# Expert blocks in two parts of the tokens, with routing of the last pair between the blocks

### What is the reference?

```python
x = x + conv(group_norm(x))           # softmax keys -> 7x7 filters of each image and channel
t = to_tokens(x)                      # (16, 256, 128)
q = tanh(ln(t))
t = t + softmax(q @ q.T / sqrt(128)) @ ln(t)
xf = ln(t).reshape(4096, 128)
probs = softmax(xf @ router_w + router_b)
topk_p, topk_i = top_k(probs, 2)
h = xf @ w1[e] + b1[e]                # for the two chosen experts e
gated = silu(h @ wg[e] + bg[e]) * (h @ wv[e] + bv[e])
t = t + sum(topk_p * (gated @ w2[e] + b2[e]))
```

### Which lines change?

The tokens are split after five of the eight pairs. Each part has its own table of rows and of results in DRAM, its own counts and its own list of blocks: 47 for the first part and 31 for the second. There are 12 rounds; the table of the first part is computed in rounds 9 to 11, and the blocks start behind round 11. The last pair's router, ranks and row scatter, and the second part's table, stand at given blocks of the block program. The blocks are fully written out, in a ring of 14; the gated transposes use one bank instead of two. The results of the first five pairs are loaded, added and stored while blocks of the second part run. The experts' weights are multiplied in rounds 1 to 8. In the rounds, the transposes of z stand ahead of the forward transform, the ranks are five products instead of 14, the scaling of the image (gbuf) and of the key probabilities (kprob) is done by ScalarE instead of VectorE, and a pair's first two row scatters are sent one round earlier.

```diff
-UNROLL = 12
-BLOCKS = -(-(2 * TOKENS // P + EXPERTS - 1) // UNROLL) * UNROLL
+SPLIT = 5
+HALVES = ((0, SPLIT), (SPLIT, PAIRS))
+COUNTS = tuple(2 * (end - begin) * PAIR_TOKENS // P + EXPERTS - 1 for begin, end in HALVES)
+BLOCKS = sum(COUNTS)
+RING = 14
...
-        rounds = PAIRS + STAGES - 1
+        rounds = PAIRS + STAGES - 3
+        LAST = PAIRS - 1
+        def base_at(e):
+            return e if e < SPLIT else e + 1
...
-        expert_rounds = [1, 2, 3, 4, 5, 6, PAIRS + 3, PAIRS + 4]
+        expert_rounds = list(range(1, EXPERTS + 1))
...
-                        pool.wait_ge(row_done, f + 1)
-                        pool.wait_ge(row2_done, f + 1)
-                        dispatch(f, range(0, TILES // 2))
+                        dispatch(f, range(1, TILES // 2))
...
+                        pool.wait_ge(row_done, e + 1)
+                        pool.wait_ge(row2_done, e + 1)
+                        dispatch(e, range(0, 1))
...
+                dispatch(LAST - 1, range(1, TILES))
+                def last_dispatch(t):
+                    pool.wait_ge(row_done, PAIRS)
+                    pool.wait_ge(row2_done, PAIRS)
+                    dispatch(LAST, range(t, t + 1))
+                experts["gpsimd"](pool, last_dispatch)
...
+                    if a is not None:
+                        act.wait_ge(krec_done, a + 1)
+                        after(act, pt_psum, a)
+                        act.activation(kprob[:, :], kexp[:, :], ACT.Copy, scale=krec[:, 0:1]).then_inc(kprob_done, 1)
...
+                        act.wait_ge(gn_bias_done, n + 1)
+                        after(act, keys_done, n - 1)
+                        after(act, gt_psum, n - 1)
+                        for s in range(2):
+                            last = act.activation(gbuf[:, n % 2, s * HW:(s + 1) * HW], xc[:, n % 2, s * HW:(s + 1) * HW], ACT.Identity,
+                                                  scale=gn_rstd[:, n % 2, s:s + 1], bias=gn_bias[:, n % 2, s:s + 1])
+                        last.then_inc(g_done, 1)
+                experts["scalar"](act, lambda: router_input(LAST), lambda: second_row(LAST), lambda: weights_exp(LAST))
...
+                def last_pair(j):
+                    if j == 2:
+                        rows_of(LAST)
+                    if j == 10:
+                        logits_of(LAST)
+                    if j == 11:
+                        best_of(LAST)
+                    if j == 12:
+                        best_index_of(LAST)
+                    if j == 13:
+                        chosen_of(LAST)
+                    if j == 14:
+                        either_of(LAST)
+                    if j == 16:
+                        exp_sum_of(LAST)
+                    if j == 17:
+                        exp_reciprocal_of(LAST)
+                    if j == 18:
+                        weights_of(LAST)
+                    if j == 19:
+                        positions_of(LAST)
+                    if j == 20:
+                        chosen_positions_of(LAST)
+                    if j == 21:
+                        slots_of(LAST)
+                    if j == 22:
+                        slot_indices_of(LAST)
+                    if j == 24:
+                        experts["tables"](dve, 1, 0)
+                    if j == 25:
+                        experts["tables"](dve, 1, 1)
+                    if j == 26:
+                        experts["tables"](dve, 1, 2)
+                    if j == 30:
+                        experts["table"](dve, 1)
...
+                        if e == LAST - 1:
+                            experts["table"](dve, 0)
...
-                    if e == PAIRS - 1:
-                        experts["tables"](dve)
+                    if e == SPLIT - 1:
+                        experts["tables"](dve, 0)
...
+                def ranks(i, e):
+                    bank = bank_t if e == LAST else bank_b
+                    if e == 0:
+                        pe.wait_ge(const_ready, 1)
+                    pe.wait_ge(either_done, e + 1)
+                    after(pe, fvar_done, through(i, B))
+                    place = bank[:, 64:64 + (TILES + 1) * EXPERTS].rearrange("p (t e) -> p t e", e=EXPERTS)
+                    pe.matmul(place, before[:, :], either[:, :, :], start=True, stop=False)
+                    for u in range(TILES):
+                        last = pe.matmul(place[:, u + 1:, :], ones[:, :], spread(either[:, u, :], 1, TILES - u),
+                                         start=False, stop=(u == TILES - 1))
+                    last.then_inc(rank_psum, 1)
+                def attention(i, d):
+                    pe.wait_ge(e_done, 4 * (d + 1))
+                    after(pe, t1_done, through(i, CC))
+                    after(pe, t2_done, d)
+                    for h in range(CHUNKS):
+                        for s in range(2):
+                            for k in range(CHUNKS):
+                                last = pe.matmul(bank_o[:, (h * 2 + s) * C:(h * 2 + s + 1) * C], e_attn[:, s, k, h * P:(h + 1) * P],
+                                                 z[:, d % 2, k * 2 + s, :], start=(k == 0), stop=(k == CHUNKS - 1))
+                    last.then_inc(attn_psum, 1)
...
+                    if d is not None and b is not None:
+                        features_of_z(i, d)
...
+                    if d is not None and c is None:
+                        attention(i, d)
...
+                    if i == rounds - 2:
+                        experts["table_columns"](pe, 0)
+                def last_pair(j):
+                    if j == 5:
+                        router_input(rounds, LAST)
+                    if j == 8:
+                        router(rounds, LAST)
+                    if j == 17:
+                        ranks(rounds, LAST)
+                    if j == 28:
+                        experts["table_columns"](pe, 1)
+                experts["tensor"](pe, last_pair)
...
+    y_second = [in_wgv[:, 0], in_wgv[:, 1], in_wgv[:, 2], in_wgv[:, 3], in_z[:, 0], in_z[:, 1], in_exp[:, 0], in_exp[:, 1]]
+    bank_k, bank_t, bank_b, bank_o, bank_s0, bank_s1, bank_d0, bank_d1 = banks
+    bank_x, bank_h, bank_g, bank_y = (bank_k, bank_d0), (bank_s0, bank_s1), bank_o, (bank_b, bank_d1)
...
+    def gpsimd(pool, last_dispatch):
+        for j in range(NB):
+            u = j % U
             pool.wait_ge(S["ys_done"], j + 1)
+            pool.indirect_dma_start(moe_dram[half_of(j)], bass.IndirectOffsetOnAxis(ap=xs[:, u, C + 1:C + 2].bitcast(U32), axis=0),
                                     ys[:, u, :], None, bounds_check=2 * TOKENS - 1, oob_is_err=False).then_inc(ys_sent[u], 16)
+            t, k = divmod(j - 23, 3)
+            if 0 <= t < TILES and k == 0:
+                last_dispatch(t)
+    def load_result(queue, p, k):
+        halves = moe_dram[p >= SPLIT].rearrange("(k n p t) c -> k n p (t c)", k=2, n=P, t=TILES)
+        into = y_second[p] if k else y_first[:, p, :, :]
+        queue.dma_start(into.rearrange("n t c -> n (t c)"), halves[k, :, p]).then_inc(y_loaded[p], 16)
+    def all_sent(queue, count):
+        for u in range(U):
+            queue.wait_ge(ys_sent[u], 16 * len(range(u, count, U)))
+    def store(queue, p):
+        queue.wait_ge(S["sum_done"], p + 1)
+        queue.dma_start(out[:, p], y_second[p]).then_inc(S["stored"], 16)
...
+        def rows_ready(k):
+            sp.wait_ge(S["table_ready"], k + 1)
+            sp.wait_ge(S["zeros_sent"], 16 * 2)
+            sp.wait_ge(S["pads_sent"], 16 * E * (k + 1))
+            for s in range(2):
+                sp.wait_ge(g["sent"][s], 16 * 2 * TILES * len(range(s, HALVES[k][1], 2)))
+        write_pads(0, range(E))
+        for j in range(NB):
+            u = j % U
+            e = j - (A - E)
+            if 0 <= e < E:
+                write_pads(1, (e,))
+            if entry(j) == 0:
+                rows_ready(half_of(j))
+            if j >= U:
+                sp.wait_ge(ys_sent[u], 16 * (j // U))
+            row0 = sp.value_load(table[0:1, half_of(j), 0, entry(j):entry(j) + 1], min_val=0, max_val=ZERO)
+            sp.dma_start(xs[:, u, :], rows_dram[half_of(j)][bass.ds(row0, P), :]).then_inc(xs_loaded[u], 16)
+            p = j - (A + U - 1)
+            if p == 0:
+                all_sent(sp, A)
+            if 0 <= p < SPLIT:
+                load_result(sp, p, 0)
+                load_result(sp, p, 1)
+        for p in range(SPLIT):
+            store(sp, p)
+        all_sent(sp, NB)
+        for p in range(SPLIT, PAIRS):
+            load_result(sp, p, 0)
+        for p in range(SPLIT, PAIRS):
+            store(sp, p)
...
+            if j == 6:
+                transposed_rows()
+            if j == 7:
+                second_row()
+            if j == 14:
+                weights_exp()
+        gatedt_copy(NB - 1)
+        all_sent(act, NB)
+        for p in range(SPLIT, PAIRS):
+            load_result(act, p, 1)
...
+            last_pair(j)
```

(150 more changed lines are left out.)

348 lines of the change are left out of this document (167 added, 181 removed).

### Where does the old version spend its time?

How to read it: one execution, slowest core, us unless ns; L and a number is a source line. 1 busy time by engine, 2 the same in 40 slices (tenths; PEclk the granted TensorE clock), 3 DMA queues, 4 the chain that set the end, 5 groups by cost and what they waited for, 6 DMA issues and landing times.

```text
span 384.6 us, 7449 instructions
## 1 busy us (share of the span) xinstructions
PE 302.8 (79%) x1731; PEld 239.7 (62%) x1732; DVE 236.7 (62%) x1006; ACT 132.4 (34%) x443; POOL 164.2 (43%) x187
## 2 busy tenths in 40 slices
PE   1686989998989899998876661599999999999200
PEld 1264667786868777777664440388878787888100
DVE  2433475488887877676866652266666676666164
ACT  0312221425152515141303012266656565666000
POOL 3000010030256565555455577046656566666400
PEclk9958896999999999989887655599999999999755
DMA  7722241221523000101010013223332322231197
GB/s 221 250 80 67 84 125 28 85 68 30 182 79 97 31 30 21 38 21 37 22 35 29 29 56 107 55 80 81 85 94 84 89 77 83 80 93 59 48 322 288
DMA packets 29945, 33.37 MB, mean 87 GB/s; under 512 B 5096, under 2 KB 23740, under 8 KB 29658
## 3 DMA queue, kind: packets, MB, share of 16 engines
q1 hardware_dynamic: 23312, 22.00, 18.9%
q0 software_dynamic: 4384, 8.60, 6.7%
q10 hardware_dynamic: 2218, 2.42, 1.8%
HBM read 21.76 MB, written 11.75 MB: 87 GB/s over the span
## 4 chain that ended last, share of the span: by engine, by line
PE 44%; issue 21%; POOL 21%; DMA 5%; DVE 4%; SPq 3%; ACT 1%; POOLq 0%; DVEq 0%; ACTq 0%
POOL rows_dram L410 15%; PE bank L1324 8%; PE bank L1312 5%; PE bank L1307 5%; PE bank L1308 5%; PE bank L1317 4%; PE bank L833 3%; DMA w_high<-moe_dram 2%; PE bank L876 2%; POOL ln_rstd L437 2%; PE bank L1302 2%; SPq L1160 2%; PE bank L978 2%; POOL ln_rstd L433 2%; PE bank L914 1%
## 5 line engine op out<-in xcount | busy, mean ns | idle before, releaser
L1132 POOL DMA_INDIRECT moe_dram<-ys,xs x72 | 70.4, 978 | 51.2 <-issue 30.8
L410 POOL DMA_INDIRECT rows_dram<-row,slot x64 | 62.7, 979 | 18.2 <-issue 18.2
L1324 PE MATMUL bank<-w_all,gatedt 128*128 x288 | 44.1, 276 | 0.2 <-ACT gatedt L1175 0.2
L1249 DVE SCALAR_TENSOR_TENSOR ys<-b_all,xs,bank 128x128 f32<-128x128 f32 x72 | 25.0, 347 | 28.5 <-issue 27.0
L1259 DVE SCALAR_TENSOR_TENSOR gated<-bank,xs,silu 128x256 f32<-128x256 f32 x72 | 34.8, 483 | 10.2 <-ACT silu L1183 7.8
L1183 ACT ACTIVATE silu<-bank 128x256 f32<-128x256 f32 x72 | 27.6, 383 | 35.7 <-PE bank L1312 35.7
L1324 PEld LDWEIGHTS bank<-w_all,gatedt 128*128 128x128 f32 x288 | 38.0, 192 | 0.4 <-issue 0.4
L1307 PE MATMUL bank<-w_high,x_high 128*128 x72 | 35.6, 494 | 0.0
L978 PE MATMUL bank<-zhat,const 121*128 121x256 f32 (+1 forms) x128 | 31.2, 399 | 0.0
L1312 PE MATMUL bank<-w_high,x_low 128*128 x72 | 30.3, 421 | 0.7 <-issue 0.7
L423 POOL TENSOR_TENSOR frstd<-fvar,minus_half 128x2 f32<-128x2 f32 x8 | 5.7, 708 | 57.5 <-DVE fvar L703 57.5
(11 more groups left out here) (172 smaller groups left out, 593.7 us busy)
## 6 DMA issues: line engine op xcount, KB each, us to landing
xs<-rows_dram SPq DMA_DIRECT2D x72, 66.0 KB, 1.8
xc<-in_x SPq DMA_DIRECT2D x8, 256.0 KB, 2.9
wgv<-in_wg SPq DMA_DIRECT2D x8, 256.0 KB, 2.9
wgv<-in_wv SPq DMA_DIRECT2D x8, 256.0 KB, 3.4
xt<-in_xt SPq DMA_DIRECT2D x4, 512.0 KB, 4.6
xt<-moe_dram SPq DMA_DIRECT2D x8, 256.0 KB, 6.0
w_high<-moe_dram SPq DMA_DIRECT2D x8, 256.0 KB, 6.6
out<-w_high ACTq DMA_DIRECT2D x8, 256.0 KB, 5.6
```

What stands on the lines that cost most here:

```text
L410: pool.indirect_dma_start(rows_dram, bass.IndirectOffsetOnAxis(ap=slot[:, f % 2, 2 * t + k:2 * t + k + 1], axis=0), row[:, f % 2, t, k, :] ...
L1132: pool.indirect_dma_start(moe_dram, bass.IndirectOffsetOnAxis(ap=xs[:, u, C + 1:C + 2].bitcast(U32), axis=0), ys[:, u, :], None, bounds_ch ...
L1324: last = pe.matmul(bank_y[v][:, 0:C], gatedt[:, v, h * P:(h + 1) * P], w2_all[:, bass.ds(e * (2 * C) + h * C, C)], start=(h == 0), stop=(h ...
```

### How long did it take before?

| | |
|---|---|
| median of 3 runs | 386.43 us |
| profiled execution | 386.41 us, span 384.6 us |
| TensorE busy | 302.8 us (79%) |
| VectorE busy | 236.7 us (62%) |
| GpSimd busy | 164.2 us (43%) |
| ScalarE busy | 132.4 us (34%) |
| GpSimd scatters of rows (L410) | 64, mean 979 ns |
| GpSimd scatters of results (L1132) | 72, mean 978 ns |
| TensorE busy from 225 to 240 us | 5.33 of 15 us, granted clock 0.50 |
| TensorE busy from 260 to 300 us | 39.84 of 40 us, granted clock 1.00 |

### What was expected?

GpSimd bounds the kernel before the blocks, then TensorE. First block 211, blocks 128 to 339, tail 15 to 354, plus 1.8 for the timed run, minus some 4 for clock: 352 us, 8 in 10 between 341 and 361.

### Did it help?

Faster: a run takes 4.4% less time than it did.

The changed kernel took 368.06 us (median of 4 runs, 366.11 to 369.94), beside 386.35 us for the kernel before: a ratio of 0.9559 with a 95% interval of 0.9457 to 0.9661. The ratio is that of the means of the fast executions; one of the four of the kernel before (390.68 us) was in a slower state and is left out of it. The kernel is faster, by 18 us in the medians where 34 were forecast, and lies outside the forecast range of 341 to 361 us. The profiled execution is the slowest of the four (369.94 us, span 368.1).

What follows compares the result with a forecast made beforehand.

Steps and rivals of the forecast that it cites:

- The main cause of the gain: Ahead of the blocks: GpSimd's row scatters hold TensorE; blocks of the first five pairs start behind round 11, 34 us sooner.
- the first block near 211 us: Start of the expert blocks behind the rounds: first block near 211 us, 34 us sooner than the 245.0 taken from before.
- let gains and costs in the rounds cancel: In the rounds: fewer rank products and earlier z about paid back by experts 6 and 7 moving into full rounds.
- the blocks, 128 us, less 4 for a higher clock: Block stage: 113.3 + 9 (six added blocks) + 6 = 128 us; some 4 us go for blocks starting at a higher clock.
- The 113.3 us taken from the kernel before: Block stage: base length, from the first block's start, taken as 245.0 us, to 358.3 us in the kernel before.
- The 4 us: Block stage: some 4 us taken off the total because blocks start at a higher clock.
- the 6 us allowed for the last pair and the early sums: Between blocks: last pair's routing, its tables, two ScalarE function switches and ten early sums on VectorE; 6 us allowed.
- GpSimd catches up: Block stage: GpSimd's 92 scatters, 116 us at 1.26 each, lag but should catch up; a ring of 14 carries the lag.
- The rival, that GpSimd sets the length of the block stage: Block stage: last pair's waits and GpSimd never catching up stretch 78 blocks to 2.0 us, 156 in all, ending at 380.
- the tail: Behind the last block: three pairs' loads, sums and stores instead of eight's; 15 us instead of 26.

### Why was the prediction wrong in size and right in direction?

**The main cause of the gain.** The forecast said that the kernel before was held by GpSimd ahead of the blocks, and that a first part of the tokens would free TensorE from waiting for the last rows. That is what happened. The first block came at 219.9 us instead of 243.9, and when blocks were again made to wait for rows that they don't need, with all else changed, TensorE stood idle for 16.4 us and the kernel took 384.22 us, a ratio to the kernel before of 1.0023 (0.9976 to 1.0070). The other part of the gain is the tail, 15.6 us instead of 26.3: five of the eight pairs' results are loaded, added and stored while blocks still run. With that put back behind the last block the tail was 24.6 us and the kernel took 376.24 us (a ratio of 0.9783, 0.9562 to 1.0004). Against these 23.9 and 10.7 us stand blocks that took 18.2 us longer.

**Step that failed: the first block near 211 us.** It came at 219.9, 8.9 us late; that is half of the 18 us by which the profiled execution (369.94 us) missed the forecast of 352. The forecast took the end of the last attention, 215.7 us, from the trace of before, took off 4.7 us for the ranks ahead of it, and let gains and costs in the rounds cancel. They did not. Beside the kernel before, round 3 began 2.8 us later (42.8 against 40.0) and took 4.4 us longer (22.2 against 17.9, at a granted clock of 0.76 against 0.93). Rounds 4 to 9 gave 2.8 us back. Round 10 took 2.8 us longer (21.4 against 18.6). From there to the first block 3.1 us were saved instead of 4.7.

What brought these terms is known in part. The late start of round 3 goes with the image scaling on ScalarE: TensorE waited 3.49 us for the first image instead of 1.60, and with the scaling and the key probabilities back on VectorE round 3 began at 40.4 us. The largest term, the half clock in round 3, stays open. With all moves inside the rounds put back, round 3 took 17.6 us at a granted clock of 0.95; with only the scaling and the key probabilities put back it took 21.7 us at 0.76, although its work is the same in these two runs.

In round 10 new work stood in VectorE's order ahead of what TensorE waited for. The first part's block table, 2.7 us of small instructions at the end of round 9, came ahead of the next pair's rows; TensorE waited 1.10 us for them, and the convolution behind that ran at half clock (1.2 GHz; the granted clock of 197.5 to 204.3 us was 0.54), 6.79 us instead of 3.73; that the wait brought the half clock is not shown. Computed in round 10, the table made the attention wait 1.4 us more, but the round took 18.3 us instead of 21.4. In another execution of the same round, with the table in its early place (the run with the first block held back), it took 19.8 us, so the gain of moving the table is between 1.5 and 3.1 us.

With the scaling, the key probabilities and the table undone together, the first block came at 209.8 us and the kernel took 361.49 us, half a microsecond above the range. Of these 10.1 us round 10 makes 3.1 and the earlier start of round 3 2.4. Another 3.4 us is a stretch of half clock in round 4 (22.1 us at a granted clock of 0.85, against 18.7) that belongs to neither: the run with the first block held back and the run with only the table moved have the changed kernel's round 4 and took 18.8 us at 1.00. The medians of the two kernels differ by 6.6 us, less than these two traces. The time of this run and that of the changed kernel were each compared with the kernel before (0.9449 and 0.9559, intervals that overlap), not with each other.

**Step that failed: the blocks, 128 us, less 4 for a higher clock.** They took 132.6 us, and between 129.9 and 133.4 in every run, however early they began: 8.6 us more than the 124 forecast. Four terms make up 8.5 of this. The 113.3 us taken from the kernel before were counted from the second block's transpose; from the first, at 243.86 us, its blocks took 114.4, which is 1.1 us. The 4 us did not come: the blocks of the kernel before began at a granted clock of 0.50 (246 to 250 us), those of the changed kernel at 0.57 (224 to 228 us), and from the first to the ninth block's last hidden product it was 13.5 us after against 12.8 before. The first block's last hidden product came 3.9 us behind its transpose instead of 2.3, since it waited 2.15 us for VectorE; that is 1.6 us. And the 6 us allowed for the last pair and the early sums were 1.8 too few. From the first block's last hidden product to that of the last block the trace has 11.6 us above 1.48 a block, the kernel before 3.8, which is 7.8 more.

The largest of these delays are, in the distances of the blocks' last hidden products: 0.8 us at the inserted router, 2.2 us at the exponential, 1.9 us at the second table, 1.9 us where SyncE's pad rows delayed the loads, 2.0 us where its result loads did, and 0.6 us at the sums. For the result loads and sums a run shows it: without them between the blocks the stage was 2.7 us shorter. The others are read from the trace alone.

For the exponential the rows are two table loads of 1.28 us, one to it and one back. By the Trainium skill, page "ScalarE activation tables: per-element evaluation and per-set limits", section "What a function is on this engine", two functions in different sets are one table load of 1283 ns apart, and the trace agrees with its 1.28 us.

**Step that held: GpSimd catches up.** The forecast let GpSimd, with 92 scatters in the block stage, fall behind and catch up again. Its scatters ran back to back, 1.28 us apart, from 269 to 324 us and then waited for VectorE again. The rival, that GpSimd sets the length of the block stage, is out: a scatter began 7.9 us behind VectorE's result at 292 us, and 0.8 us behind it at 326 us and for most of the blocks from there on. GpSimd's lag did take a part of the ring's lead, as loads waited for its scatters: 12.1 us from a load to its transpose at 244 us, 8.3 us at 276 us. The span of a scatter on GpSimd is not its end: the last one is 0.98 us long, and its data landed 2.10 us after its start, 1.1 us behind its end. The Trainium skill says the same, page "Perfetto Trace Analysis", section "DMA Instruction — SWDGE (GPSIMD)": the profiler's end is that of writing the descriptors, not of moving the data.

**Step that held: the tail.** 15 us forecast, 15.6 measured. The direction was reasoned (three pairs instead of eight); the size was a judgement and not a sum, so that it came this close is in part luck.

### What carries over to other kernels?

When a stage is freed from a wait, look next at what each in-order engine has queued ahead of the stage's first inputs: here a block table of 2.7 us on VectorE, ahead of rows that TensorE waited for, made a round 1.5 to 3.1 us longer than the same table behind them, where it still cost TensorE 1.4 us of waiting. Work slipped between the blocks of a tight loop is priced by the engine it stands on and the loop's slack there: with a second DMA per block on the queue that feeds the loop (SyncE's here), a load came every 2.3 us where a block takes 1.48, and TensorE waited as soon as the ring's lead was used up; one function of another table cost two table loads, and 2.2 us in the blocks around it. And in a sum whose parts are rounds at either clock, give the clock a term of its own with a sign that is open, rather than a credit.

### What did the runs show of the hardware that was not expected?

The half clock of TensorE differs between executions of the same instructions. Round 4 of the changed kernel took 22.1 us at a granted clock of 0.85; in two runs whose edits lie behind that round it took 18.8 us at 1.00. That is as much as some parts of the change were worth.

The length of a wait does not tell what the clock will do behind it. In round 10 TensorE waited 1.10, 1.21 and 1.47 us for the same rows in three runs (the changed kernel, the first block held back, and scaling, key probabilities and table undone), and the convolution's 16 products behind that took 6.79, 5.22 and 3.73 us. The last is full clock. So it is not shown that the wait in the changed kernel brought the half clock; what decides it stays open.
